# Two transformer layers on one core: order of the opening's transfers, of the last down products, and of the second attention's first batch

**Profiler page.** The page is one execution under the profiler, slowest core; times in us unless marked ns, Lnnn a source line. Parts: engine busy times, 40 slices in busy tenths (PEclk is TensorE's granted clock), DMA queues, the critical chain, the costliest instruction groups (busy, mean ns, idle before and its releaser), DMA issues. The chain is left out here.

```text
span 3037.2 us, 45430 instructions
## 1 busy us (share of the span) xinstructions
PE 2909.4 (96%) x16020; PEld 2344.5 (77%) x16020; DVE 1355.3 (45%) x3638; ACT 1311.2 (43%) x3273; POOL 883.2 (29%) x740
## 2 busy tenths in 40 slices
PE   6899999997999999999799999699999999999999
PEld 4677777775888888888677778488888888888887
DVE  6777777775322222222566666343233332222222
ACT  4777778775423333323366666432222232111111
POOL 3788888883011110011355555200000000000000
PEclk9999999999999999999899999899999999999999
DMA  3011111115111110111211111411111141111111
GB/s 143 29 47 50 50 50 50 43 40 189 67 49 49 49 47 10 43 49 39 87 45 66 48 63 58 160 42 70 56 56 56 56 156 53 68 44 42 42 42 42
DMA packets 90847, 185.39 MB, mean 61 GB/s; under 512 B 10304, under 2 KB 12992, under 8 KB 88192
## 3 DMA queue, kind: packets, MB, share of 16 engines
q1 hardware_dynamic: 83712, 169.91, 16.3%
q10 hardware_dynamic: 6912, 12.59, 1.2%
HBM read 131.01 MB, written 51.45 MB: 60 GB/s over the span
## 5 line engine op out<-in xcount | busy, mean ns | idle before, releaser
L97 PE MATMUL m_psU<-m_hh,m_up_high 128*128 128x512 f32 x1024 | 403.9, 394 | 12.5 <-PEq L54 6.8
L99 PE MATMUL m_psU<-m_hh,m_up_low 128*128 128x512 f32 x1024 | 399.8, 390 | 0.0
L98 PE MATMUL m_psU<-m_hl,m_up_high 128*128 128x512 f32 x1024 | 399.6, 390 | 0.0
L99 PE MATMUL m_psD<-m_down_high,m_ul 128*128 128x512 f32 x1024 | 398.5, 389 | 0.0
L97 PE MATMUL m_psD<-m_down_high,m_uh 128*128 128x512 f32 x1024 | 398.4, 389 | 0.0
L98 PE MATMUL m_psD<-m_down_low,m_uh 128*128 128x512 f32 x1024 | 398.3, 389 | 0.0
L2602 DVE TENSOR_TENSOR m_u<-m_psU,m_gate 128x512 f32<-128x512 f32 x128 | 88.6, 692 | 604.9 <-PE m_psU L99 604.9
L1599 ACT ACTIVATE m_act<-m_psU,m_b 128x512 f32<-128x512 f32 x128 | 88.1, 688 | 447.8 <-PE m_psU L99 447.8
L721 ACT ACTIVATE a_prob<-a_prob,a_nmax 128x256 f32<-128x256 f32 x512 | 253.2, 498 | 24.5 <-DVE a_nmax L1224 24.5
L97 PE MATMUL a_psF<-a_qkv_high,a_hh 128*128 128x512 f32 (+1 forms) x640 | 243.7, 381 | 20.7 <-PEq L54 13.5
L616 POOL TENSOR_TENSOR a_prob<-a_prob,a_rd 128x512 f32<-128x512 f32 x208 | 232.6, 1136 | 104.4 <-DVE a_rd L1234 103.5
(11 more groups left out here) (199 smaller groups left out, 5831.9 us busy)
## 6 DMA issues: line engine op xcount, KB each, us to landing
a_xin<-x SPq DMA_DIRECT2D x32, 512.0 KB, 4.6
a_xres<-x SPq DMA_DIRECT2D x64, 256.0 KB, 4.0
x<-a_y SPq DMA_DIRECT2D x64, 256.0 KB, 2.0
m_xin<-x SPq DMA_DIRECT2D x64, 256.0 KB, 5.0
m_xres<-x SPq DMA_DIRECT2D x64, 256.0 KB, 5.3
x<-m_y SPq DMA_DIRECT2D x64, 256.0 KB, 2.1
hidden<-m_h SPq DMA_DIRECT2D x8, 1024.0 KB, 5.0
x3h<-m_y SPq DMA_DIRECT2D x32, 256.0 KB, 2.2
```

The source lines that it names most:

```text
L97: eng.matmul(out, stat[0], mov[0], start=first, stop=False)
L98: eng.matmul(out, stat[0], mov[1], start=False, stop=False)
L99: return eng.matmul(out, stat[1], mov[0], start=False, stop=last)
```

**Old kernel.**

| what | value |
|---|---|
| median of 3 runs | 3052.35 us (3049.43 to 3058.31) |
| profiled execution, own time | 3039.44 us |
| its span | 3037.2 us |
| mean granted TensorE clock | 0.987 |
| TensorE busy | 2909.4 us, 96% |
| VectorE, ScalarE, GpSimd busy | 45%, 43%, 29% |
| TensorE busy in 0 to 80 us | 52.96 us |
| TensorE busy in 1480 to 1560 us | 67.16 us |
| TensorE busy in 2200 to 2990 us | 788.72 us |

**Computes.**

```python
# layer 0: B=16, L=256, C=512, 16 heads of 32, hidden 2048
ada = silu(cond) @ Wada.T + bada             # six sections of 512: gamma1,2 scale1,2 shift1,2
x = x + attn(ln(x) * (scale1 + 1) + shift1) * gamma1     # unit-length q and k, scaled per head
h = gelu((ln(x) * (scale2 + 1) + shift2) @ Wfc1.T + bfc1)
x = x + (h @ Wfc2.T + bfc2) * gamma2
# layer 1: 8 query heads of 64, one key/value head, hidden 2048
h = rms(x) * (ln1_w * (1 + cond @ ln1_tw.T))
q, k = rope(h @ Wq.T), rope(h @ Wk.T);  v = h @ Wv.T
x = x + softmax(q @ k.T / 8) @ v @ Wo.T
h = rms(x) * (ln2_w * (1 + cond @ ln2_tw.T))
x = x + (silu(h @ Wg.T) * (h @ Wu.T)) @ Wd.T
```

**Modification.** It has five parts. In the opening, the synchronising queue issues only the conditions' transfer and then the first section's; the six other small transfers are issued by ScalarE's queue, and VectorE's four angle operations move from before the first section's rows to behind the second's. In both MLPs, the last block's remaining down products are done row tile by row tile, each bank with a semaphore of its own, in place of chunk by chunk with one count for all four. In the MLP of layer 0, VectorE and GpSimd also interleave the drain of the last block with the next stage's first normalisation, and the last two residual tiles are loaded into a free buffer instead of waiting for the two that are shared. In the attention of layer 1, the first batch's query/key/value products are ordered by row tile. There VectorE's part of splitting the output weights comes one batch later.

```diff
-                for dst, src in [(cond[:, :, :], io["condT"]), (fold[:, :], io["fold"]), (bada_feat[:, :, :], io["badaF"]),
-                                 (lnw[:, :, :], io["lnwF"]), (ident[:, :], io["ident"])]:
-                    sp.dma_start(dst, src).then_inc(early_loaded, 16)
-                for dst, src in [(pos[:, :], io["posT"]), (freq[:, :], io["freq"].partition_broadcast(P))]:
-                    sp.dma_start(dst, src).then_inc(angles_loaded, 16)
+                sp.dma_start(cond[:, :, :], io["condT"]).then_inc(cond_loaded, 16)
                 load_section(0)
...
-                act.wait_ge(early_loaded, 80)
+                for dst, src in [(ident[:, :], io["ident"]), (fold[:, :], io["fold"]), (bada_feat[:, :, :], io["badaF"]),
+                                 (lnw[:, :, :], io["lnwF"])]:
+                    act.dma_start(dst, src).then_inc(early_loaded, 16)
+                for dst, src in [(pos[:, :], io["posT"]), (freq[:, :], io["freq"].partition_broadcast(P))]:
+                    act.dma_start(dst, src).then_inc(angles_loaded, 16)
+                act.wait_ge(cond_loaded, 16)
...
-                    angles()
-                    dve.wait_ge(early_loaded, 80)
                     take_rows(0)
                     for t in range(TB):
                         layer_norm(first, t)
                         normalise(first, t)
                     take_rows(1)
+                    angles()
+                    dve.wait_ge(early_loaded, 64)
...
 # MLP of layer 0, loads (SyncE)
+                    if b.value() == NB - 1 and t >= TB:
+                        sp.wait_ge(ul_ready, NB * NJ)
+                        sp.dma_start(act32[:, t - TB, :], scratch["x1"][bass.ds((b.value() * TT + t) * P, P), :])\
+                          .then_inc(last_loaded[t - TB], 16)
+                        return
...
 # GpSimd
-                        if b.value() == NB and s < TB:
-                            attend.root(pool, At(0, 0), s)
-                        if s == OUT_AT and (b - 1).live(NB):
-                            for t in range(TT if b.value() < NB else TB):
+                        if b.value() == NB and s == 0:
+                            attend.root(pool, At(0, 0), 0)
+                            scale(b - 1, 0)
+                            attend.root(pool, At(0, 0), 1)
+                            add(b - 1, 0)
+                            residual(b - 1, 1)
...
 # TensorE
+                    for t, steps in ((0, (NJ - 3, NJ - 2)), (1, (NJ - 3, NJ - 2)), (0, (NJ - 1,)), (1, (NJ - 1,)),
+                                     (2, (NJ - 3, NJ - 2, NJ - 1)), (3, (NJ - 3, NJ - 2, NJ - 1))):
+                        for j in steps:
+                            pe.wait_ge(ul_ready, b.count(NJ, j + 1))
+                            last = split_products(pe, psD[t][:, :], (uh[:, j % 4, t * P:(t + 1) * P], ul[:, j % 4, t * P:(t + 1) * P]),
+                                                  [w[:, j, :] for w in W2], j == 0, j == NJ - 1)
+                        if steps[-1] == NJ - 1:
+                            last.then_inc(last_down[t], 1)
...
 # VectorE
-                        if b.value() == NB and s == OUT_AT:
-                            for pair in range(2):
-                                attend.low(dve, At(0, 0), pair)
-                            for t in range(TB, TT):
-                                last_residual(t)
...
-                            for t in range(TB):
-                                attend.root_mean_square(dve, At(0, 0), t)
+                            add_bias(b - 1, 0)
+                            attend.root_mean_square(dve, At(0, 0), 0)
+                            add_bias(b - 1, 1)
+                            attend.root_mean_square(dve, At(0, 0), 1)
                             for t in range(TB):
                                 attend.normalise(dve, At(0, 0), t)
+                            add_bias(b - 1, 2)
+                            last_residual(2)
+                            add_bias(b - 1, 3)
+                            attend.low(dve, At(0, 0), 0)
+                            last_residual(3)
+                            attend.low(dve, At(0, 0), 1)
...
 # attention of layer 1, TensorE (ScalarE's takes follow the same order)
                     if front:
                         project_qkv(b + 1, 0, 0)
+                    if (b + 1).first():
+                        project_qkv(b + 1, 0, 1)
+                    if front:
                         project_qkv(b + 1, 1, 0)
...
-                    if front:
+                    if front and now:
                         project_qkv(b + 1, 0, 1)
...
-                    if (b + 1).first():
+                    if b.first():
                         for n in range(AHEAD, len(weights.order)):
                             weights.rest(dve, n)
...
 # MLP of layer 1, TensorE
+                    for t in range(TT):
+                        for j in range(NJ - DOWN, NJ):
+                            pe.wait_ge(ul_ready, b.count(NJ, j + 1))
+                            last = split_products(pe, psD[t][:, :], (uh[:, j % 4, t * P:(t + 1) * P], ul[:, j % 4, t * P:(t + 1) * P]),
+                                                  [w[:, j, :] for w in WD], j == 0, j == NJ - 1)
+                        last.then_inc(last_down[t], 1)
...
                 def residual(b, t):
-                    dve.wait_ge(down_ready, b.count(NJ, NJ))
+                    if b.value() == NV - 1:
+                        dve.wait_ge(last_down[t], 1)
+                    else:
+                        dve.wait_ge(down_ready, b.count(NJ, NJ))
```

More of the change, by code:

```diff
@@ L443, in attention_l0 @@
         rope = nc.alloc_sbuf_tensor_at("a0_rope", [P, NT, 2, HALF], F32, offset=xres_base)
-        early_loaded, angles_loaded, bada_loaded = sem("early_loaded"), sem("angles_loaded"), sem("bada_loaded")
+        cond_loaded, early_loaded, angles_loaded, bada_loaded = sem("cond_loaded"), sem("early_loaded"), sem("angles_loaded"), sem("bada_loaded")
         section_loaded = [sem(f"section_loaded{i}") for i in range(NM)]
@@ L850, in _ @@
             def _(pe):
-                pe.wait_ge(early_loaded, 80)
                 pe.wait_ge(silu_ready, 1)
@@ L1066, in opening @@
                     section_product(1)
+                    pe.wait_ge(early_loaded, 64)
                     transposes_h(first, 0)
@@ L1484, in mlp_l0 @@
         y_bias, y_gamma, y_ready = sem("y_bias"), sem("y_gamma"), sem("y_ready")
-        last_gamma, last_ready = sem("last_gamma"), sem("last_ready")
+        last_loaded = [sem(f"last_loaded{i}") for i in range(TB)]
+        last_down, last_gamma, last_ready = [sem(f"last_down{t}") for t in range(TT)], sem("last_gamma"), sem("last_ready")
         TAKEN = 4
@@ L1547, in body @@
                         load_next_input()
-                    for t in range(TT):
-                        if (b - 1).live(NB):
+                    if b.value() == NB:
+                        for t in range(TT):
+                            back(b - 1, t)
+                        for t in range(TT):
+                            store(b - 1, t)
+                    elif (b - 1).live(NB):
+                        for t in range(TT):
                             back(b - 1, t)
@@ L1570, in residual, with scale @@
                 def residual(b, t):
+                    scale(b, t)
+                    add(b, t)
+                def scale(b, t):
                     pool.wait_ge(gamma_loaded, b.count(32, 32))
@@ L1573, in residual, with add @@
                     pool.tensor_tensor(y[:, t, :], y[:, t, :], gamma[:, t // TB, :], ALU.mult).then_inc(y_gamma, 1)
+                def add(b, t):
                     pool.wait_ge(res_loaded[t % 2], b.count(32, 16 * (t // 2 + 1)))
@@ L1582, in body @@
                     for s in range(NJ):
-                        if b.value() == NB and s < TB:
-                            attend.root(pool, At(0, 0), s)
-                        if s == OUT_AT and (b - 1).live(NB):
-                            for t in range(TT if b.value() < NB else TB):
+                        if b.value() == NB and s == 0:
[4 more added lines that the diff above has]
+                            residual(b - 1, 1)
+                        if s == OUT_AT and (b - 1).live(NB) and b.value() < NB:
+                            for t in range(TT):
                                 residual(b - 1, t)
@@ L1656, in down, with last_downs @@
                     last.then_inc(down_ready, 1)
+                def last_downs():
+                    b = At(0, NB - 1)
+                    for t, steps in ((0, (NJ - 3, NJ - 2)), (1, (NJ - 3, NJ - 2)), (0, (NJ - 1,)), (1, (NJ - 1,)),
[6 more added lines that the diff above has]
+                            last.then_inc(last_down[t], 1)
                 def body(b):
@@ L1662, in body @@
                         bb, j = chunk(b, s, DOWN)
-                        if bb.live(NB):
```

(32 more changed lines are left out.)

**Estimate beforehand.** TensorE was taken as busy 96% of the span with unchanged products, so only waits at four places could shrink. The terms 2.8 + 4.5 + 3.2 - 1.5 + 1.9 gave 10.9 us gained: 3041.5 us, range 3034 to 3049.

**Effect.** Run time stayed within half a per cent, down by 0.42%.

The changed kernel takes 3036.61 us (median of 7 runs, 3033.49 to 3040.61) against 3048.05 us for the kernel before (7 runs, 3044.62 to 3058.31). The ratio is 0.9958, with a 95% interval of 0.9945 to 0.997: 11.4 us by the medians, 12.8 us by the ratio. With four more runs the median of before fell from 3052.35 to 3048.05 us. Timed again on a second chip, the changed kernel took 3036.34 us against 3046.17 us, ratio 0.9963 (0.9951 to 0.9975).

What follows compares the result with a forecast made beforehand.

Steps and rivals of the forecast that it cites:

- Opening: Start of the kernel: first section's transfer issued near 1.2 us instead of 4.01, angle operations fitting beside the fold; 2.8 us gained.
- Drain of the first MLP: End of the first MLP: last store 6 to 6.5 us after the last product instead of 10.9; 4.5 us gained.
- First batch of the second attention: Start of the second attention: first rotation some 2 us earlier, weight split away from beside the second; 3.2 us gained.
- shared bank: Start of the second attention: the second tile's two halves share a bank; about 0.7 us lost.
- The split's return one batch later: Second attention's next batch: the output weights' split, moved there, costs about 0.8 us.
- End: End of the kernel: of four additions at 0.62 us each, one is left behind the last product; 1.9 us gained.
- Strongest way to a slower time: First MLP's drain holds up the hidden rows' split; later weight split stalls softmax 5 us or more; about 3056 us.

**Why the prediction was right, and where it missed.**

The main cause of the gain is that TensorE waits less at four places while it does the same 16,020 products: it gets its first weights earlier, the first MLP's drain stores its last rows earlier, the rotated heads of the second attention are ready earlier, and fewer additions are left behind the last product. The changed kernel is 11.4 us faster by the medians (3048.05 to 3036.61 us; ratio 0.9958, 0.9945 to 0.997), where 10.9 us was forecast. In its trace TensorE is idle for 3033.3 - 2916.9 = 116.4 us of the span, and for 3037.2 - 2909.4 = 127.8 us in that of the kernel before. That the sum came out so near is partly luck: one term was 1.5 us too large and another 1.6 us too small. The forecast time of 3041.5 us was 4.9 us too high, mostly since it was counted down from a median of 3052.35 us, of three runs, which more runs moved to 3048.05.

- **Opening, forecast 2.8 us: held.** It was argued that the first product waits for a transfer queued behind seven small ones, and that the moved angle operations fit beside TensorE's fold. The transfer was issued 2.84 us and the product started 2.82 us earlier, and the first attention product came at 24.38 us in place of 27.24. Alone this part gave a ratio of 0.999 (0.998 to 0.9999), 3 us, with 0.3 to 6.1 us possible.
- **Drain of the first MLP, forecast 4.5 us: mis-sized, it gave 3.0.** The next block can't start before the drain's last store has landed: in all ten traces its first product came 3.6 us after the issue of that store. The forecast had the store come 6 to 6.5 us after the last product, by eight VectorE operations of 0.62 us. There were eight, but the store came 8.1 us after it, and the next block's first product 11.75 us after the last down product's start, where it had come after 14.77. The step that missed is the price of those operations beside GpSimd. The second normalisation took 1.48 us where the first took 0.48, and the multiplication and addition of the third tile took 0.98 and 1.57 us where those of the fourth took 0.68 and 0.69, since GpSimd was working on the first two tiles at that time: (1.48 - 0.48) + (0.98 - 0.68) + (1.57 - 0.69) = 2.2 us more. The 1.48 us operation began 0.06 us after a GpSimd addition and ended 0.28 us behind it. The Trainium skill, page SBUF — State Buffer, section "Who interferes with whom", says that VectorE and GpSimd share a pair of ports, that a VectorE operation such as a tensor_scalar, the form of this normalisation, can enter a mode that takes the pair, and that whoever issues first then holds it for its whole instruction while the other fully blocks; the trace agrees in this place, 1.48 us beside the GpSimd addition against 0.48 us without one. The trace of before already had such a slow form: the two subtractions of the next block's input took 3.33 us together beside GpSimd, and 0.68 us each in the changed kernel.
- **First batch of the second attention, forecast 3.2 us less 0.7 for a shared bank: mis-sized, it gave 4.1 net.** The rotated heads' transposes moved from 18.09 to 13.97 us after the block's first product. The wait for GpSimd's rotations fell from 6.39 to 3.38 us, 3.0 us, so that term was right. The bank's wait was 0.62 us, as forecast, but it cost nothing net: a wait of 0.95 us for the second tile's normalised input, which the forecast did not count, went away with the new order. The remaining 0.8 us is no wait at all: the same 56 products kept TensorE busy for 10.0 us in place of 10.8, at a granted clock of 0.87 in place of 0.78. The forecast had no term for the clock. Both halves of the change count. With the old row order put back the waits grew by 1.4 us and the transposes came at 15.69 us. With only the split put back they came at 17.47 us, and the wait ahead of them was 6.17 us, as GpSimd's rotation steps beside the split took 1.71 and 1.23 us in place of 0.80 and 0.26.
- **The split's return one batch later, forecast 0.8 us: held.** The second batch's transposes that wait for the output's low part came 25.24 us after the first rotated heads' in place of 24.18, 1.1 us later, and 24.05 us after them with the split put back. That kernel was neither faster nor clearly slower than the changed one: 3037.11 us, ratio 0.9972 (0.9962 to 0.9981), against 0.9963 and 0.9958 for the whole change. So the later split gains by the traces, and by no timing.
- **End, forecast 1.9 us: held.** Behind the first addition that follows all products 6.2 us were left before, and 4.2 us after. From the last product's start to the end of the span it is 6.7 us in each of the three traces with the old order and 4.6 us in each of the seven with the new one. Alone this part measured a ratio of 0.9992 (0.9983 to 1.0002), which by itself does not show a gain.
- **Strongest way to a slower time: did not occur.** It was that the drain's new order holds up the next block's input and the later split stalls the softmax. The drain did delay the transposes of that input, by 2.1 us and not the 1 us forecast, but they lay off the path: the drain's last addition ended 5.8 us after they began. The later split cost 1.1 us and not 5.

By the traces the parts are 2.8 + 3.0 + 4.1 - 1.1 + 2.0 = 10.8 us, against 11.4 us by the medians. By separate timings the attribution is weaker. The opening, the seam (drain and first batch together) and the end, each put alone into the kernel before, gave 3.0, 0.9 and 2.4 us, 6.3 us together where the whole gave 11.3 to 12.8. The seam alone took 3043.95 us (ratio 0.9997, 0.9988 to 1.0006); taken out of the whole it was worth 3.4 us, uncertain by 4.7. The opening and the end without the seam gave 7.9 us (5.2 to 11.0), where 5 was expected.

The traces show part of the reason. From the last down product's start to the 401st product of the next block the four traces without the seam's change need 85.5 to 86.6 us, the changed kernel 80.5 in both of its traces, and the seam alone 83.5 us, though its waits are nearly as short: in the 25 us behind the block's first product its granted clock was 0.75, and 0.86 in the whole change. Whether that is usual for that kernel or was chance stays open, so some 5.6 us for the seam are read from the traces and not shown by a timing.

The two profiled spans (3037.2 and 3033.3 us) show 3.9 us and not 11.4 because the trace of before was one of that kernel's fastest executions. A kernel whose program is identical up to the last block, where only the last down products were reordered, began its second attention at 1490.40 us, where the trace of before has 1482.36, with the same waits; from 660 to 720 us its granted clock was 0.86 and not 0.97. Its products kept TensorE busy for 2917.5 us, as those of the changed kernel did for 2916.9, where the trace of before has 2909.4. So that kernel is the better one to compare with: its span is 3042.4 us, 9.1 us above the changed kernel's, and the parts that it lacks are worth 8.8 us by the sum of the traces. A run's time is 2.2 us above its own span (3039.44 against 3037.2 us); the 13 to 15 us that seemed to lie between span and median were mostly this one fast trace.

**What to carry to other kernels.**

At a seam between two stages count each VectorE operation at its price beside GpSimd, not at its price alone. Bulk work such as a weight split is worth moving away from GpSimd's critical steps, but count what it costs where it lands: here it took 2.8 us off one wait and put 1.2 us into the next batch. When a new order adds a wait, look for the old one that it removes: the bank's 0.62 us stood where 0.95 us had been. Order the last products by output bank, so that all but one of the final additions and stores run beneath products. When a change is worth tenths of a per cent, compare the waits and the distances between fixed instructions in several traces, not the positions or the spans of two single ones.

**What the runs showed of the hardware that was not expected.**

- Two executions of the same instructions drifted 8 us apart in 1490 us. What differed in the rows was the granted clock: 0.94 and 0.85 from 30 to 60 us, 0.97 and 0.86 from 660 to 720 us. These are stretches in which TensorE waits often: it was busy for 22.30 us of the 30 in both.
- The section's transfer took 6.3 us from issue to use at either place in the queue (4.01 to 10.32 us, 1.17 to 7.50 us), so six small transfers ahead cost only their issue slots, and the same six on ScalarE's queue beside it cost it nothing that shows.
- After the seam the granted clock of the first 25 us was 0.75 to 0.78 in the four traces with the old seam, where TensorE had waited some 13.5 us. It was 0.86 in the changed kernel, twice, and in the one without its opening, where it had waited 8.38 us, and yet 0.75 in the kernel with the seam alone after the same wait. With the shorter wait but the old row order it was 0.78, and with the shorter wait but the split in its old place 0.76. So the clock was higher only where both the wait ahead of the block and the one ahead of the rotated heads were short, and there in three traces of four.
